# A Householder tridiagonalization: waits left out, the order of a step rearranged, part of a step moved between engines

### What is the reference?

```python
L = jnp.diag(deg) - A
L_norm = d_inv_sqrt[:, None] * L * d_inv_sqrt[None, :]
_, U = jnp.linalg.eigh(L_norm)
agg = jnp.einsum('mn,bnd->bmd', U.T, features)
h = jax.nn.relu(agg @ W1 + b1)
out = h @ W2 + b2
return jnp.einsum('nm,bmd->bnd', U, out)
```

### What does the change do?

On VectorE a step is cut into small functions, which are called in two orders. For n ≤ 5, norm and pivot are computed on VectorE (before: ScalarE and GpSimd), and independent operations are put between an operation and the one that needs its result; the third part of `x` waits for `w_done`. For n > 5, the split dot product now serves n = 6 as well; `y` is `summed` times a masked `r` plus `known`, which GpSimd computes, and `xe` is written ahead of `x`. `gs` is taken from `rec` and `half` without `r`. GpSimd's `dots2` is put together from three parts for n > 5. Waits that another wait implies are dropped on all engines. At the end of a panel GpSimd clears the panel, and VectorE takes half of ScalarE's copies. The diff, cut to its core (`split_x`, `split_rest`, `panel_products`, `correct` and `sum_correction` keep their arithmetic; `from_root` to `next_begun` hold the removed lines' operations):

```diff
-                                TT(sn[:, :], half[:, :], pair[:, 0:1], ALU.mult).then_inc(sn_ready, 1)
-                                if n <= C_FIRST:
-                                    correct()
-                                dve.wait_ge(sn_ready, t + 1)
-                                STT(out=v[:, kb:kb + 1], in0=unit, scalar=sn[:, 0:1], in1=x[:, kb:kb + 1], op0=ALU.mult, op1=ALU.add).then_inc(v_ready, 1)
-                                has_pair = ch.done(STT(out=pair[:, 1:2], in0=sn[:, :], scalar=al_ps, in1=sn[:, :], op0=ALU.add, op1=ALU.mult))
-                                if n <= C_FIRST:
-                                    sum_correction()
-                                dve.wait_ge(zero_ready, t + 1)
-                                ch.reach(has_pair)
-                                TS(pair[:, :], pair[:, :], zero[:, 0:1], None, ALU.max).then_inc(g_ready, 1)
...
+                                def scale_gs():
+                                    return ch.done(STT(out=gs[:, :], in0=rec[:, 0:1], scalar=g, in1=half[:, :], op0=ALU.mult, op1=ALU.mult))
+
+                                def scale_xg(has):
+                                    if first:
+                                        dve.wait_ge(below_ready, t + 1)
+                                    ch.reach(has)
+                                    return ch.done(TS(xg[:, B], minus_below[:, B], gs[:, 0:1], -4.0, ALU.mult, ALU.mult))
...
+                                def dot_ax():
                                     dve.wait_ge(ax_ready, t + 1)
                                     rows_sum(v[:, B], ax[:, B], dots[:, :], junk[:, B]).then_inc(dots_ready, 1)
+
+                                def finish_y():
+                                    dve.wait_ge(column_ready, 3 * t + 2)
+                                    ch.step(STT(out=rax[:, B], in0=ax[:, B], scalar=r[:, 0:1], in1=zc[:, B], op0=ALU.mult, op1=ALU.subtract))
+                                    return ch.done(TT(y[:, B], rax[:, B], below, ALU.mult))
...
+                                if n <= C_FIRST:
+                                    dve.wait_ge(x_new, t + 1)
+                                    TT(part[:, 0:1], x[:, kb:kb + 1], unit, ALU.mult).then_inc(pivot_ready, 1)
+                                    rows_sum(x[:, B], x[:, B], part[:, 1:2], junk2[:, B]).then_inc(norm_ready, 1)
+                                    panel_products()
+                                    dve.wait_ge(begun_x, t + 1)
+                                    has_split = split_x()
+                                    dve.wait_ge(w_done, t + 1)
+                                    split_rest(has_split)
+                                    has_pair = from_root()
+                                    correct()
+                                    shift_of(has_pair)
+                                    sum_correction()
+                                    pivot_of_v()
+                                    has_pair = second_of_pair()
+                                    dve.wait_ge(av_ready, t + 1)
+                                    has_summed = sum_av()
+                                    guard_pair(has_pair)
+                                    finish_ax(has_summed)
+                                    reciprocals()
+                                    dot_ax()
+                                    scale_r()
+                                    scale_xg(scale_gs())
+                                    has_y = finish_y()
+                                    ch.reach(has_y)
+                                    dve.wait_ge(f_ready, t + 1)
+                                    next_x().then_inc(x_new, 1)
+                                    next_begun().then_inc(begun_x, 1)
                                 else:
+                                    dve.wait_ge(x_new, t + 1)
+                                    dve.wait_ge(begun_x, t + 1)
+                                    split_rest(split_x())
+                                    panel_products()
+                                    shift_of(from_root())
+                                    pivot_of_v()
+                                    guard_pair(second_of_pair())
+                                    dve.wait_ge(w_done, t + 1)
+                                    correct()
+                                    reciprocals()
+                                    sum_correction()
+                                    has_r = scale_r()
+                                    scale_gs()
+                                    ch.reach(has_r)
+                                    TS(below_r[:, B], below, r[:, 0:1], None, ALU.mult).then_inc(below_r_ready, 1)
                                     dve.wait_ge(corr_ready, t + 1)
                                     has_partial = ch.done(rows_sum(v[:, B], corr[:, B, 0], partial[:, :], junk[:, B]))
-                                ch.reach(has_r)
-                                has_gs = ch.done(STT(out=gs[:, :], in0=g, scalar=-1.0, in1=r[:, :], op0=ALU.mult, op1=ALU.mult))
-                                dve.wait_ge(below_ready, t + 1)
-                                ch.reach(has_gs)
-                                has_xg = ch.done(TS(xg[:, B], minus_below[:, B], gs[:, 0:1], None, ALU.mult))
-                                if n > DOT_LAST:
+                                    scale_xg(has_partial)
                                     dve.wait_ge(av_ready, t + 1)
-                                    ch.reach(has_partial)
                                     rows_sum(av[:, B, 0:SPLIT], v[:, B].rearrange("p (b o) -> p b o", o=1).to_broadcast([P, n, SPLIT]), dots[:, :], junk3[:, B, :], partial[:, 0:1]).then_inc(dots_ready, 1)
-                                    ch.step(V.tensor_reduce(summed[:, B], av[:, B, 0:SPLIT], AX, ALU.add))
-                                    TT(ax[:, B], summed[:, B], corr[:, B, 0], ALU.add).then_inc(ax_ready, 1)
-                                    dve.wait_ge(ax_ready, t + 1)
-                                dve.wait_ge(column_ready, 3 * t + 2)
-                                ch.step(STT(out=rax[:, B], in0=ax[:, B], scalar=r[:, 0:1], in1=zc[:, B], op0=ALU.mult, op1=ALU.subtract))
-                                ch.step(TT(y[:, B], rax[:, B], below, ALU.mult))
-
-                                dve.wait_ge(f_ready, t + 1)
-                                STT(out=x[:, B], in0=xg[:, B], scalar=f_ps, in1=y[:, B], op0=ALU.mult, op1=ALU.add).then_inc(x_new, 1)
-                                ch.step(STT(out=xe[:, B, 0], in0=xg[:, B], scalar=f_ps, in1=y[:, B], op0=ALU.mult, op1=ALU.add))
+                                    has_summed = sum_av()
+                                    ch.reach(has_summed)
+                                    has_rax = ch.done(TT(rax[:, B], summed[:, B], below_r[:, B], ALU.mult))
+                                    finish_ax(has_summed)
+                                    ch.reach(has_rax)
+                                    dve.wait_ge(known_ready, t + 1)
+                                    has_y = ch.done(TT(y[:, B], rax[:, B], known[:, B], ALU.add))
+                                    ch.reach(has_y)
+                                    dve.wait_ge(f_ready, t + 1)
+                                    next_begun().then_inc(begun_x, 1)
+                                    next_x().then_inc(x_new, 1)
                                 assert ch.n == step_ops[kb], (n, ch.n)
...
                         V.sem_inc(panel_full, 1)
-                        dve.wait_ge(saved, (pan + 1) * (16 * SEGS))
                         dve.wait_ge(turned, pan + 1)
-                        V.memset(VW[:, :, :], 0.0).then_inc(cleared, 1)
-                        V.memset(WVn[:, :, :], 0.0).then_inc(cleared, 1)
+                        for lo, hi in halves[kb]:
+                            V.tensor_copy(WVT[:, lo:hi], psT2[:, lo:hi]).then_inc(turned_out, 1)
                         dve.wait_ge(cleared, pan * 2 + 4)
...
                                 act.wait_ge(x_new, t + 1)
-                                nc.scalar.activation(junk2[:, B], x[:, B], ACT.Square, accum_out=part[:, 1:2]).then_inc(norm_ready, 1)
+                                if n > C_FIRST:
+                                    nc.scalar.activation(junk2[:, B], x[:, B], ACT.Square, accum_out=part[:, 1:2]).then_inc(norm_ready, 1)
...
 
                         act.wait_ge(turned, pan + 1)
-                        for to, ps in ((VWT, psT), (WVT, psT2)):
-                            for lo, hi in halves[kb]:
-                                copy(to[:, lo:hi], ps[:, lo:hi]).then_inc(turned_out, 1)
+                        for lo, hi in halves[kb]:
+                            copy(VWT[:, lo:hi], psT[:, lo:hi]).then_inc(turned_out, 1)
...
                 def store_w(t, B, n, s, i):
-                    pool.wait_ge(v_stored, 2 * t + 4)
                     pool.wait_ge(a_ready, t + 1)
```

(106 more changed lines are left out.)

91 lines of the change are left out of this document (35 added, 56 removed).

### What did one profiled run look like?

How to read it: one execution, slowest core, us unless ns; L and a number is a source line. 1 busy time by engine, 2 the same in 40 slices (tenths; PEclk the granted TensorE clock), 3 DMA queues, 4 the chain that set the end, 5 groups by cost and what they waited for, 6 DMA issues and landing times. The chain is left out here.

```text
span 10445.0 us, 277037 instructions
## 1 busy us (share of the span) xinstructions
PE 5873.8 (56%) x90802; PEld 4965.9 (48%) x90802; DVE 7800.0 (75%) x37370; ACT 3157.5 (30%) x13125; POOL 3370.2 (32%) x13882
## 2 busy tenths in 40 slices
PE   5888888887777777666555554430000001027866
PEld 5777877776666676566555444430000000014433
DVE  6777777777777888888888888877888898972122
ACT  2222233333333333333333333330223343511100
POOL 1222333333333344444444444441112243620000
PEclk5555555555555555555555555555555555568988
DMA  0000000000000000000000000000000000000000
GB/s 22 1 1 1 1 1 1 1 1 1 1 1 1 1 1 1 1 1 1 1 1 1 1 1 1 1 3 1 0 0 0 0 0 0 0 0 10 18 16 16
DMA packets 103591, 30.76 MB, mean 3 GB/s; under 512 B 81587, under 2 KB 99763, under 8 KB 102838
## 3 DMA queue, kind: packets, MB, share of 16 engines
q1 hardware_dynamic: 102838, 23.96, 1.0%
HBM read 17.31 MB, written 6.64 MB: 2 GB/s over the span
## 5 line engine op out<-in xcount | busy, mean ns | idle before, releaser
L417 PEld LDWEIGHTS banks<-xe,parts 128*128 128x128 bf16 x78336 | 2499.7, 107 | 243.9 <-DVE xe L225 202.1
L417 PE MATMUL banks<-xe,parts 128*128 128x3 bf16 x78336 | 2388.9, 167 | 182.1 <-DVE xe L225 166.8
L425 PE MATMUL banks<-dots,ones 128*128 128x1 f32 x2048 | 600.4, 362 | 1292.0 <-DVE dots L144 1292.0
L425 PEld LDWEIGHTS banks<-dots,ones 128*128 128x128 f32 x2048 | 512.8, 311 | 1379.4 <-DVE dots L144 1379.4
L1313 PE MATMUL row<-ident,key 128*128 128x128 f32 x48 | 11.8, 428 | 1526.1 <-DVEq L1239 1526.1
L427 PE MATMUL banks<-dots,ones 128*128 128x1 f32 x2048 | 600.1, 362 | 311.4 <-POOL dots L492 285.1
L1313 PEld LDWEIGHTS row<-ident,key 128*128 128x128 f32 x48 | 9.4, 224 | 1530.7 <-DVEq L1239 1530.7
L407 PE MATMUL banks<-cpart,ones 128*128 128x32 f32 (+3 forms) x2048 | 709.1, 447 | 27.2 <-DVE cpart L219 19.9
L427 PEld LDWEIGHTS banks<-dots,ones 128*128 128x128 f32 x2048 | 512.6, 311 | 399.0 <-POOL dots L492 398.4
L477 POOL TENSOR_TENSOR pivot_sn<-ident,sn 128x1 f32<-128x1 f32 x1024 | 196.1, 191 | 1515.8 <-DVE sn L253 1515.8
L380 ACT ACTIVATE WVn<-u,minus_g 128x8 f32<-128x8 f32 (+7 forms) x1024 | 304.8, 298 | 1174.6 <-POOL u L486 1174.6
(11 more groups left out here) (624 smaller groups left out, 15774.1 us busy)
## 6 DMA issues: line engine op xcount, KB each, us to landing
B<-in_adj_dram SPq DMA_DIRECT2D x2, 4096.0 KB, 13.6
B<-in_x_dram SPq DMA_DIRECT2D x8, 512.0 KB, 7.1
out_dram<-B SPq DMA_DIRECT2D x8, 512.0 KB, 6.4
colidx<-index_dram SPq DMA_DIRECT2D x1, 513.0 KB, 3.8
etab_all<-e_row SPq DMA_DIRECT2D x1, 512.5 KB, 3.5
tmp<-scr SPq DMA_DIRECT2D x1, 512.0 KB, 5.1
v_dram<-VW SPq DMA_DIRECT2D x16, 32.0 KB, 2.4
B<-v_dram SPq DMA_DIRECT2D x1, 512.0 KB, 3.8
```

The lines of the kernel that those rows point to most:

```text
L417: last = nc.tensor.matmul(av[:, bo, 0:SPLIT], parts[:, k, bi, bo * P:(bo + 1) * P], xe[:, bi, :], start=(k == 0 and bi == kb), stop=(k == ...
L425: nc.tensor.matmul(f_ps, ones[:, :], dots[:, :], start=True, stop=True).then_inc(f_ready, 1)
```

### What were the times without the change?

| what | value |
|---|---|
| median of 3 runs | 10441.08 us (10433.04 to 10444.84) |
| profiled execution | 10446.82 us, span 10445.0 us |
| busy: DVE / PE / PEld / POOL / ACT | 75% / 56% / 48% / 32% / 30% |
| VectorE busy in 4000 to 5000 us of the span | 839.70 us |
| VectorE busy in 6000 to 7000 us | 800.38 us |

### What did the forecast say?

For the 1,024 successive steps, it took VectorE's chain as the bound, with TensorE's product still bounding n = 7 and 8. Terms summed to 310 us, less 20 us kept back: 10,150 us predicted, between 10,010 and 10,300 us.

### Faster or slower?

Faster: a run takes 3.2% less time than it did.

The changed kernel takes 10109.55 us (median of 4 runs, 10106.75 to 10111.64) against 10442.96 us for the kernel before in the same session: a ratio of 0.9682, 95% interval 0.9665 to 0.9699. It is faster by 333 us.

A forecast was written before the change was run, and what follows sets the result against it.

The forecast's parts named there:

- one to four blocks: Steps at n ≤ 4: filled gaps minus norm and pivot save 0.4 us a step, 205 us over 512 steps.
- The gaps: VectorE's waits between dependent short operations, n ≤ 5: six or seven filled at about 0.1 us each, 0.6 to 0.7 us.
- The price of norm and pivot: Two operations moved to VectorE for n ≤ 5: estimated to cost 0.25 us a step for both, hardly delaying the root.
- Five blocks: Steps at n = 5: TensorE's product ends later and the gaps lie under it, so nothing to 30 us gained.
- Six blocks: n = 6: dot product starts when av is there; step end 1.36 to about 1.0 us, 50 us over 128 steps.
- Seven and eight blocks: n = 7 and 8: product still bounds; its start and the last operations gain about 0.1 us, 25 us over 256 steps.
- The way to the other side: n ≤ 5: w_done 0.5 us late, added operations bare; net loss 0.2 us a step, about 10,570 us; slower: chance 0.08.
- The panel ends: The 32 ends of panels: about 1 us gained at each, 30 us together.
- new waits on GpSimd: Allowance against the summed gain: 20 us kept back for new waits on GpSimd.

### Why was the prediction right in the sum, and where its terms were wrong?

**The main cause.** The changed kernel took 10109.55 us against 10442.96 us, 333 us less, and 246 us of the stages' gain lie in the last four stages, with one to four blocks (234 us in steps without the end of a panel, for which 205 us had been forecast). There a step lasts as long as VectorE's chain of short dependent operations, except in the narrow half of the panels at four blocks, where the sum of the product now starts 0.04 us after TensorE's last matmul. The new order runs two such chains (the guarded pair, its reciprocal and the scale `r`; and the sum of the product, `ax` and the dot product) through each other instead of one behind the other. With that order alone put back, and everything else of the change kept, the kernel took 10428.91 us, 312 us more than the changed kernel; a step at four blocks and panel width 48 took 5.49 us instead of 4.97 us, with 2.56 us instead of 2.04 us from the first `pair` to the dot product. Some of the 312 us, about 0.08 us a step or 50 us, comes from a collision of x with a GpSimd operation, which the old order brings about in nearly every step and the new one in some; the rest, about 260 us, is the order itself and one wait a step that came back with it.

**The gaps, counted singly.** The prediction reckoned six or seven gaps of 0.1 us, less 0.25 us for the two operations of norm and pivot that came to VectorE, 0.4 us a step. At one to four blocks the steps without a panel end became 0.47 us shorter on the average, but the parts were others. The price of norm and pivot was mis-sized: at four blocks and width 48 the panel's products start 0.45 us after x in the changed kernel, with norm and pivot ahead of them, and started 0.41 us after it in the kernel before, where they waited for the end of the write of `xe`. With norm and pivot put back on ScalarE and GpSimd the kernel took 10121.68 us, no difference that the runs resolve. So the move is worth nothing in sum, neither 0.25 us lost nor a gain. The order put back cost the same steps 0.55 us each, about 0.47 us without the collision, where 0.6 to 0.7 us had been reckoned for the gaps. That 0.4 us was near is thus in part luck.

**The waits left out had no price in the sum.** The prediction put the waits that others imply at nothing, without a reason. Put back on all engines, they brought the kernel to 10249.49 us, 129 us more, on the average 0.13 us in each of 1,024 steps. By stages it is 81 us for one to four blocks and 59 us for five to eight. This term was missing in the sum.

**Five blocks: just outside the forecast.** The forecast was nothing to 30 us, since TensorE's product ends later there. It does set the step: the sum of the product starts 0.04 us after the last matmul at every panel width (medians). But the product itself now starts later, and the stage took 817.2 us against 815.8 us; without panel ends its steps took 5.8 us more. With norm and pivot back on ScalarE and GpSimd the stage took 805.3 us, so here their move costs 11.9 us.

**Six blocks: this step failed.** The prediction said that the dot product would start as soon as the product was there, so that the end of a step would lose 0.35 to 0.4 us, 50 us in the stage. The stage gained 7.6 us, 3.5 us of it in steps without a panel end. First, the product's end does not decide: in the changed kernel its last matmul ended 0.20, 0.54, 0.89 and 1.23 us before the dot product started, at panel widths 16, 32, 48 and 64 (medians). What stands in front are four operations on VectorE behind `r`, among them the partial dot product that the split form needs. The dot product starts 0.72 us after `r` in the changed kernel, 0.69 us before the change and 0.76 us where the split form stood alone in the old kernel, and x comes 1.85 us after `r` (width 32), before the change 1.64 us: the end of the step became longer, not shorter. The split form alone, with nothing else changed, made the kernel slower, 10489.75 us against 10449.95 us beside it. Second, with `xg` moved behind the dot product, the dot product came 0.13 us sooner and the stage still took 973.7 us, because GpSimd's list from `r` to `dots2` (1.86 us, before the change 1.54 us; the change put operations there) decides when TensorE is free for the next product. The small gain comes from there too: with `dots2` put together as before and the rest kept, the stage took 997.5 us, 24.9 us more. The error was to read the end of the step along one engine, and not to follow what has to be out of TensorE's queue before the next step can start.

**Seven and eight blocks: right in direction, a third of the size.** The forecast was 25 us; the stages gained 82.8 us, 72.1 us of it in steps without a panel end. The missed mechanism is the same queue: in the kernel before, the late `dots2` kept its two matmuls in front of the next product. With `dots2` put together as before and the rest of the change kept, the kernel took 10219.78 us, 100 us more; the stages of eight and seven blocks lost 59.1 us of their 82.8 us, the product starting 1.02 us after x instead of 0.79 us. At eight blocks the steps without a panel end then took 1052.1 us, as long as before the change, against 1018.6 us in the changed kernel. Putting the implied waits back cost these two stages 23.8 us.

**The way to the other side** was a late `w_done`, for which the third part of x now waits. It does wait, and at five blocks it shows: at panel width 16 the third part starts 1.41 us after x, 0.03 us behind the write of `W`, where it had started after 1.11 us; the product starts after 1.73 us instead of 1.55 us, though the matmuls ahead of it in TensorE's queue start no later (1.10 us, before 1.12 us), and the step takes 5.43 us instead of 5.21 us (medians). At width 64 the third part comes 0.36 us behind `W`, so that `W` holds nothing up. Nor does it at four blocks and width 48: the third part starts 1.44 us after x, but the root ends 1.21 + 0.26 = 1.47 us after x, and the operations from the root on could start no sooner. No run leaves this wait out alone.

The panel ends, forecast at 30 us, came near: the 31 steps that hold one gained 31.7 us together, with the ordinary step in each. The single effects don't add up to 333 us: at eight blocks the old `dots2` alone takes back the whole gain of the steps, and the waits alone 13.2 us of it. The forecast, 10,150 us between 10,010 and 10,300 us, held, and partly by luck: counted by steps without a panel end, the term at six blocks was too high by 46 us and that at seven and eight too low by 47 us. The kernel came out 40 us faster mostly because the term at one to four blocks was too low by 29 us and 20 us had been kept back for new waits on GpSimd.

### What carries over to other kernels?

In a loop of short dependent operations on one engine, look for two chains that stand one behind the other and run them through each other; this was worth more here than any operation saved. Follow a step past its last operation: what sits ahead of the next step's first matmul in TensorE's queue, and which engine feeds it, can set the period while every busy share looks harmless. And where a step is 4 to 8 us long, count the waits too: three of them cost 0.06 to 0.07 us each here.

### What was not expected of the hardware?

A wait that is already met costs time. Put back in front of one operation on VectorE and two on GpSimd, such a wait moved the start of each by 0.06 to 0.07 us (medians). The 11,691 instructions by which the kernel with the implied waits put back exceeds the changed one (276,962 against 265,271), with the same numbers of operations on every engine, cost 129 us. The Trainium skill, "VectorE: DVE Perf Modes", section "Rules for kernel authors", advises for chained operations "Minimize op *count*, not sems", and its section "The DRAIN you can't avoid" reports that semaphores between eight copies cost nothing. For this kernel the measurements say otherwise: VectorE's operations rose by 2,544, and the kernel became faster. The Trainium skill, "Perfetto Trace Analysis", section "Identifying Dependency Chains", says that an instruction waiting on several engines may get separate semaphore instructions in front of it; the instruction counts agree with that.

A VectorE operation that reads two tiles took 0.36 us where a GpSimd operation started 0.05 us after it, and 0.23 us where the GpSimd operation had started 0.09 us before it (x and `cpart`, at 4461.50 and 4416.35 us of the two timelines at four blocks; `cpart` of the changed kernel started at 4416.26 us). It was so throughout the steps for n ≤ 5 of the changed kernel and of four kernels made from it: x took 0.34 us on the average with `cpart` 0.05 us behind it, 0.28 us with `cpart` 0.01 us ahead, and 0.23 us with `cpart` 0.09 us ahead. The Trainium skill, "SBUF — State Buffer", section "Who interferes with whom", states that a VectorE instruction with two SBUF inputs contends with a GpSimd instruction that reads SBUF; the first case agrees with it.

With `xg` moved behind the dot product, the dot product at eight blocks started 0.15 us after the product's last matmul, and 0.04 us after it in the changed kernel (medians over the steps at w = 32). In 128 steps that is 14 us, and the stage of eight blocks lost 13.9 us. The move puts two waits in front of the dot product, first for `partial` and then for the product, and the program has one instruction more in each of these steps (265,655 against 265,271). Two waits alone are not the cause: the kernel before has the same two in the other order, and its dot product also starts 0.04 us after the last matmul. Whether their order is the cause stays open.
